# Transposes of small masked products by VectorE in place, and a new layout of the factors B

## The diff under test

- The masked products are laid out by sample: 32 columns for each sample, its 16 columns twice, first times -0.5, then times 0.5. The mask leaves them nonzero only in the diagonal 32 by 32 blocks.
- VectorE transposes each 32 by 32 block in place (`t_turn`, `td_turn`) into SBUF. TensorE's three transposes of a tile and the bank `t_bank` are gone; the splits into high and low parts read SBUF.
- The factors B are stored twice for each adapter and brought as 32 rows a sample into all 128 partitions, in one buffer for gate and up (`b_raw`) and another for down (`b_dn_raw`). ScalarE rounds all 128 partitions, VectorE's `split_rows` turns them in place into minus the high part in 16 rows and the low part in 16 rows of each sample.
- `adapt_down` of the previous tile comes ahead of the last dense group of a tile instead of behind it, and the addition to x (`h_sum`, `h_part`) moves ahead by one place in the orders of VectorE and ScalarE.
- `blocks` is laid over `stage`; each of the two B buffers is loaded again once its last reader of the tile before is done.

```diff
@@ -111,7 +111,8 @@
         stage = sb("stage", [P, 4, STAGE])
         a_raw = sb("a_raw", [P, 2, SAMPLES, AGU + AD])
-        b_raw = sb("b_raw", [P, BROW])
+        b_raw = sb("b_raw", [P, 2 * F])
+        b_dn_raw = sb("b_dn_raw", [P, H])
         b_gu = sb("b_gu", [P, 2, F], F32R)
         b_dn = sb("b_dn", [P, H], F32R)
         mix_raw = sb("mix_raw", [P, P])
...
@@ -125,16 +126,18 @@
         h_hi = sb("h_hi", [P, H], F32R)
         h_lo = sb("h_lo", [P, H], F32R)
         act_sb = sb("act_sb", [P, FC * P])
-        blocks = sb("blocks", [P, QUADS, BATCH, Q])
         at_hi = sb("at_hi", [P, 2, BATCH, P], F32R)
         at_lo = sb("at_lo", [P, 2, BATCH, P], F32R)
-        t_own = sb("t_own", [P, 2, 2, SR])
+        t_own = sb("t_own", [P, 2, SAMPLES, 2, RANK])
+        tt_raw = sb("tt_raw", [P, 2, P])
         tt_hi = sb("tt_hi", [P, 2, P], F32R)
         tt_lo = sb("tt_lo", [P, 2, P], F32R)
-        td_own = sb("td_own", [P, 2, SR])
+        td_own = sb("td_own", [P, SAMPLES, 2, RANK])
+        tdt_raw = sb("tdt_raw", [P, P])
         tdt_hi = sb("tdt_hi", [P, P], F32R)
         tdt_lo = sb("tdt_lo", [P, P], F32R)
-        own = sb("own", [P, SR])
+        own = sb("own", [P, SAMPLES, 2, RANK])
+        of_lo = sb("of_lo", [P, 1])
         ident = sb("ident", [P, P])
         idx = sb("idx", [2, indices.shape[1]], I32)
...
@@ -218,6 +220,7 @@
         slots = [stage[:, n, :] for n in range(4)]
+        blocks = stage[:, 0, :].rearrange("p (k c j) -> p k c j", k=QUADS, j=Q)
         at_raw = stage[:, 2:4, :].rearrange("p s (q c j) -> p s q c j", q=QUADS, j=Q)
         slots += [xr[:, n, :] for n in range(2)]
         a_flat = a_raw[:, 1].rearrange("p s n -> p (s n)")
...
@@ -237,9 +240,17 @@
         def piece_of(g, j, c):
             return (j * 2 + g) * HC + c
-        def b_half(tile):
-            return (slice(0, SR), slice(SR, P)) if tile.parity == 0 else (slice(SR, P), slice(0, SR))
+        def both(ap):
+            return ap.rearrange("p (s r) -> p s r", s=SAMPLES).unsqueeze(2).to_broadcast([P, SAMPLES, 2, RANK])
+        def flat(ap):
+            return ap.rearrange("p s d r -> p (s d r)")
+        def b_raw_cols(j):
+            return b_raw[:].rearrange("p (g f) -> p g f", g=2)[:, :, gu_cols(j)]
         def by_chunk(ap, n):
...
@@ -305,13 +312,21 @@
                                  ).then_inc(a_ld[tile.parity], 16)
             def load_b(tile, which, first=False):
-                if not first:
-                    sp.wait_ge(bd_done, tile.times(1, -1))
+                if not first:
+                    sp.wait_ge(b_done, tile.times(NS))
                 for s in range(SAMPLES):
-                    at = SR * tile.parity + RANK * s
-                    sp.dma_start(b_raw[at:at + RANK, :],
-                                 b_all[bass.ds(which[s], 1)].rearrange("a r n -> (a r) n")
-                                 ).then_inc(b_ld[tile.parity], 16)
+                    sp.dma_start(b_raw[2 * RANK * s:2 * RANK * (s + 1), :],
+                                 b_all[bass.ds(which[s], 1), :, 0:2 * F].rearrange("a r n -> (a r) n")
+                                 ).then_inc(b_ld, 16)
+            def load_b_down(tile, which, first=False):
+                if not first:
+                    sp.wait_ge(bd_done, tile.times(1))
+                for s in range(SAMPLES):
+                    sp.dma_start(b_dn_raw[2 * RANK * s:2 * RANK * (s + 1), :],
+                                 b_all[bass.ds(which[s], 1), :, 2 * F:].rearrange("a r n -> (a r) n")
+                                 ).then_inc(bd_ld, 16)
             def load_mix(tile, first=False):
                 which = [sp.value_load(idx[1:2, bass.ds(tile.times(SAMPLES, s), 1)], min_val=0,
...
@@ -381,7 +397,7 @@
             load_a(t0 + 1, of_t1, first=True)
             for n in range(GU_PIECES + 4, GU_PIECES + 8):
                 load_piece(n)
-            load_b(t0 + 1, of_t1, first=True)
+            load_b(t0 + 1, of_t1)
             for n in range(GU_PIECES + 8, len(pieces)):
                 load_piece(n)
             load_xt(t0 + 2)
...
@@ -392,6 +408,7 @@
             load_x(t0, first=True)
             load_a(t0 + 2, of_t2)
             load_b(t0 + 2, of_t2)
+            load_b_down(t0 + 1, of_t1)
             def step(i, more=True, head=False, tail=False):
...
@@ -412,6 +429,8 @@
                     get(i, 2)
                 if more:
                     load_b(i + 2, which)
+                if not tail:
+                    load_b_down(i + 1, adapters(i + 1))
                 store(i - 1)
             step(t0 + 1, head=True)
...
@@ -463,20 +482,16 @@
                 hi(a_down_to(wd_hi), a_down_from(tile)).then_inc(ad_hi_done, 1)
             def b_slice(tile, j, first=False):
-                half, _ = b_half(tile)
-                act.wait_ge(b_ld[tile.parity], tile.of_parity(16 * SAMPLES))
+                act.wait_ge(b_ld, tile.times(16 * SAMPLES, 16 * SAMPLES))
                 if not first:
                     act.wait_ge(up_mm, tile.times(NS, j + 1 - NS))
-                hi(b_gu[half, :, gu_cols(j)],
-                   b_raw[half, 0:2 * F].rearrange("p (g f) -> p g f", g=2)[:, :, gu_cols(j)]
-                   ).then_inc(b_hi_done, 1)
+                hi(b_gu[:, :, gu_cols(j)], b_raw_cols(j)).then_inc(b_hi_done, 1)
             def b_down(tile, first=False):
-                half, _ = b_half(tile)
-                act.wait_ge(b_ld[tile.parity], tile.of_parity(16 * SAMPLES))
+                act.wait_ge(bd_ld, tile.times(16 * SAMPLES, 16 * SAMPLES))
                 if not first:
                     act.wait_ge(d_mm, tile.times(1))
-                hi(b_dn[half, :], b_raw[half, BD0:]).then_inc(bd_hi_done, 1)
+                hi(b_dn[:], b_dn_raw[:]).then_inc(bd_hi_done, 1)
             def mix(tile, first=False):
                 act.wait_ge(mix_ld, tile.times(16 * SAMPLES, 16 * SAMPLES))
...
@@ -519,14 +534,15 @@
             def t_t(tile):
-                act.wait_ge(tt_mm, tile.times(1, 1))
-                hi(tt_hi[:], tt_ps).then_inc(tt_hi_done, 1)
+                act.wait_ge(tt_turned, tile.times(1, 1))
+                act.wait_ge(up_mm, tile.times(NS))
+                hi(tt_hi[:], tt_raw[:]).then_inc(tt_hi_done, 1)
             def td_t(tile, first=False):
-                act.wait_ge(tdt_mm, tile.times(1, 1))
+                act.wait_ge(tdt_turned, tile.times(1, 1))
                 if not first:
                     act.wait_ge(d_mm, tile.times(1))
-                hi(tdt_hi[:], tdt_ps).then_inc(tdt_hi_done, 1)
+                hi(tdt_hi[:], tdt_raw[:]).then_inc(tdt_hi_done, 1)
             def h_part(tile, first=False):
                 act.wait_ge(h_done, tile.times(1, 1))
...
@@ -593,8 +609,8 @@
                 if nxt:
                     b_slice(i + 1, 1)
                 act_t(i, 0)
+                h_part(i - 1, first=second)
                 silu(i, 2, second=second)
-                h_part(i - 1, first=second)
                 act_t(i, 1)
                 if nxt:
                     b_slice(i + 1, 2)
...
@@ -639,17 +655,19 @@
                 dve.wait_ge(ad_hi_done, tile.times(1, 1))
                 lo(a_down_to(wd_lo), a_down_from(tile), a_down_to(wd_hi)).then_inc(ad_done, 1)
+            def split_rows(dst, src):
+                return nc.vector.scalar_tensor_tensor(dst, src, of_lo[:, 0:1], dst.bitcast(F32), ALU.mult,
+                                                      ALU.subtract)
             def b_slice(tile, j):
-                half, other = b_half(tile)
                 dve.wait_ge(b_hi_done, tile.times(NS, j + 1))
-                lo(b_gu[other, :, gu_cols(j)],
-                   b_raw[half, 0:2 * F].rearrange("p (g f) -> p g f", g=2)[:, :, gu_cols(j)],
-                   b_gu[half, :, gu_cols(j)]).then_inc(b_done, 1)
+                split_rows(b_gu[:, :, gu_cols(j)], b_raw_cols(j)).then_inc(b_done, 1)
             def b_down(tile):
-                half, other = b_half(tile)
                 dve.wait_ge(bd_hi_done, tile.times(1, 1))
-                lo(b_dn[other, :], b_raw[half, BD0:], b_dn[half, :]).then_inc(bd_done, 1)
+                split_rows(b_dn[:], b_dn_raw[:]).then_inc(bd_done, 1)
             def mix(tile):
                 dve.wait_ge(mix_hi_done, tile.times(1, 1))
...
@@ -694,24 +712,39 @@
                 dve.wait_ge(t_mm, tile.times(1, 1))
                 if not first:
-                    dve.wait_ge(tt_mm, tile.times(1))
+                    dve.wait_ge(tt_turned, tile.times(1))
                 for g in range(2):
-                    last = nc.vector.tensor_tensor(t_own[:, g], twice(gu_ps[g][:, 0:SR]), twice(own[:]), ALU.mult)
+                    last = nc.vector.tensor_tensor(t_own[:, g], both(gu_ps[g][:, 0:SR]), own[:], ALU.mult)
                 last.then_inc(t_done, 1)
+            def t_turn(tile, first=False):
+                dve.wait_ge(t_done, tile.times(1, 1))
+                if not first:
+                    dve.wait_ge(tt_done, tile.times(1))
```

(69 more changed lines are left out.)

## What the kernel has to compute

```python
def lora_add(base, inp, A, B):
    t = jnp.einsum('bri,bni->bnr', A[idx], inp)            # "first product", rank 16
    return base + jnp.einsum('bor,bnr->bno', B[idx], t) * 0.5

gate = lora_add(x @ W_gate.T, x, A_gate, B_gate)           # W_gate, W_up: 1376 x 512
up   = lora_add(x @ W_up.T,   x, A_up,   B_up)
act  = silu(gate) * up
x = x + lora_add(act @ W_down.T, act, A_down, B_down)      # W_down: 512 x 1376
x = x + jnp.einsum('bct,bcd->bdt', x, weights[condition])  # c, d: 32
```

## Baseline

| | |
|---|---|
| time, median of 3 runs | 959.56 us |
| time of the profiled execution | 960.65 us |
| its span | 958.8 us |
| PE busy (matmuls) | 936.1 us, 98% |
| PE weight loads | 837.1 us, 87% |
| DVE busy | 508.3 us, 53% |
| ACT busy | 342.1 us, 36% |
| hardware DMA queue | 125.04 MB, 54.7% of 16 engines |
| chain that ended last | PE 94%, DMA 2%, DVE 2% |
| transposes of `t_own` (L836) | 64 matmuls, 271 ns each |
| transposes of `td_own` (L918) | 32 matmuls, 272 ns each |
| loads of B | 128 transfers of 204.0 KB |

### Profiler output for the unedited kernel

The page is one execution under the profiler, slowest core; times in us unless marked ns, Lnnn a source line. Parts: engine busy times, 40 slices in busy tenths (PEclk is TensorE's granted clock), DMA queues, the critical chain, the costliest instruction groups (busy, mean ns, idle before and its releaser), DMA issues.

```text
span 958.8 us, 16509 instructions
## 1 busy us (share of the span) xinstructions
PE 936.1 (98%) x5190; PEld 837.1 (87%) x5190; DVE 508.3 (53%) x837; ACT 342.1 (36%) x581; POOL 0.9 (0%) x7
## 2 busy tenths in 40 slices
PE   6889999999999999999999999999999999999998
PEld 5779888988889988889888889998889888889896
DVE  3854655454655454655555654545654545654543
ACT  4742334232334232333232333232433233433321
POOL 0000000000000000000000000000000000000000
PEclk9889999999999999999999999999999999999999
DMA  8866555456545456545556545566545556545522
GB/s 216 252 134 147 129 133 121 113 132 146 131 116 129 115 134 146 128 122 124 117 135 144 128 121 127 117 135 146 127 117 125 122 135 146 127 114 126 115 63 65
DMA packets 125668, 125.24 MB, mean 131 GB/s; under 512 B 51442, under 2 KB 102132, under 8 KB 123604
## 3 DMA queue, kind: packets, MB, share of 16 engines
q1 hardware_dynamic: 125652, 125.04, 54.7%
HBM read 94.50 MB, written 30.47 MB: 130 GB/s over the span
## 4 chain that ended last, share of the span: by engine, by line
PE 94%; DMA 2%; DVE 2%; SPq 1%; issue 1%; ACT 0%; ACTq 0%; DVEq 0%
PE d_banks L908 30%; PE gu_ps L859 17%; PE gu_ps L856 17%; PE gu_ps L857 17%; PE gu_ps L871 4%; PE gu_ps L873 4%; DMA b_raw<-in_b_all 1%; DMA stage<-in_w_down 1%; PE d_banks L927 1%; PE d_banks L929 1%; PE mix_ps L940 1%; PE t_bank L836 1%; PE mix_ps L939 1%; PE mix_ps L941 1%; DVE b_gu L622 1%
## 5 line engine op out<-in xcount | busy, mean ns | idle before, releaser
L856 PE MATMUL gu_ps<-wgu_hi,xt_hi 128*128 128x480 f32 x768 | 292.6, 381 | 3.6 <-DVE wgu_lo L622 1.9
L859 PE MATMUL gu_ps<-wgu_hi,xt_lo 128*128 128x480 f32 x768 | 292.4, 381 | 0.0
L857 PE MATMUL gu_ps<-wgu_lo,xt_hi 128*128 128x480 f32 x768 | 292.2, 380 | 0.0
L856 PEld LDWEIGHTS gu_ps<-wgu_hi,xt_hi 128*128 128x128 f32 x768 | 144.8, 189 | 27.4 <-DVE wgu_lo L622 2.7
L859 PEld LDWEIGHTS gu_ps<-wgu_hi,xt_lo 128*128 128x128 f32 x768 | 144.4, 188 | 23.1
L857 PEld LDWEIGHTS gu_ps<-wgu_lo,xt_hi 128*128 128x128 f32 x768 | 144.4, 188 | 22.9
L908 PE MATMUL d_banks<-wd_hi,at_hi 128*128 128x256 f32 (+2 forms) x704 | 157.7, 305 | 3.2 <-DVE wd_lo L622 0.6
L908 PE MATMUL d_banks<-wd_lo,at_hi 128*128 128x256 f32 (+2 forms) x704 | 152.7, 298 | 0.0
L908 PE MATMUL d_banks<-wd_hi,at_lo 128*128 128x256 f32 (+2 forms) x704 | 152.5, 298 | 0.0
L441 ACT ACTIVATE at_hi<-stage 128x512 fp32r<-128x512 f32 (+1 forms) x92 | 54.8, 596 | 245.5 <-DMA stage<-turned 245.2
L908 PEld LDWEIGHTS d_banks<-wd_hi,at_hi 128*128 128x128 f32 (+1 forms) x704 | 119.6, 190 | 17.4 <-issue 14.2
(11 more groups left out here) (65 smaller groups left out, 626.4 us busy)
## 6 DMA issues: line engine op xcount, KB each, us to landing
b_raw<-in_b_all SPq DMA_DIRECT2D x128, 204.0 KB, 6.0
a_raw<-in_a_all SPq DMA_DIRECT2D x128, 152.0 KB, 2.4
turned<-blocks SPq DMA_DIRECT2D x61, 256.0 KB, 2.4
stage<-turned SPq DMA_DIRECT2D x244, 64.0 KB, 1.9
xt_raw<-in_x_cols SPq DMA_DIRECT2D x32, 256.0 KB, 6.6
xr<-in_x_rows SPq DMA_DIRECT2D x32, 256.0 KB, 3.1
out<-xr SPq DMA_DIRECT2D x32, 256.0 KB, 6.8
turned<-blocks SPq DMA_DIRECT2D x31, 192.0 KB, 2.4
```

What stands on the lines that cost most here:

```text
L856: nc.tensor.matmul(ps, xt_hi[:, p, c, :], w_hi, start=(c == 0), stop=False)
L857: nc.tensor.matmul(ps, xt_hi[:, p, c, :], w_lo, start=False, stop=False)
L859: last = nc.tensor.matmul(ps, xt_lo[:, p, c, :], w_hi, start=False, stop=(j == 0 and c == HC - 1))
```

## On the chip

The edit cost 9.2% of the run time.

| | before | after |
|---|---|---|
| time, median | 959.73 us (4 runs) | 1048.03 us (4 runs) |
| ratio, 95% interval | | 1.092 [1.0904, 1.0937] |
| span of the profiled execution | 958.8 us | 1047.2 us |
| PE busy, share of the span | 936.1 us, 98% | 952.3 us, 91% |
| bytes on the hardware DMA queue | 125.04 MB | 151.79 MB |

What follows compares the result with a forecast made beforehand. The prediction took TensorE as the bound: 959.6 us, less 17.5 for transposes and stall over some 30 tiles, plus 3.5 at the start, gives 945.6; it forecast 946 us, between 941 and 953.

Steps and rivals of the forecast that it cites:

- TensorE bounds the kernel: Whole kernel: matmuls start one behind the other from tile to tile, so work removed from TensorE's order shortens the time.
- The new work falls on engines with room: VectorE gets two block transposes, 0.7 us together; the first stands 4 us ahead of its use; splits of B keep their time.
- In the steady part 27 MB more ride on queues about 55% busy: Steady part, DMA queues: the 27 MB more were given no cost in the sum.
- The transposes and the stall: TensorE, each tile: transposes 0.22 and 0.11 us, stall before the next down product about 0.25; together 0.58, some 17.5 over 30 tiles.
- The down adapter's low part comes in time: At adapt_down, the tightest place: VectorE ends the low part at 476.09, TensorE comes at about 476.4; expected to hold.
- The start costs 3.5 us: Kernel start, DMA 89% busy: B's first two loads grow 0.8 and 0.6 MB, 5.6 us, of which 3.5 on the path.
- The strongest way to the other side: Each tile waits 1 us more from delayed activations or late low part: about 975 us; chance of slower 0.04 overall.

## Looking back

### Why the prediction was wrong

The main cause of the slower time is SyncE's own stream of instructions. The change loads the down factors of B by four transfers of their own and reads their four indices a second time. That is 4.6 us more of SyncE in each tile. SyncE had stood waiting for VectorE only 1.9 us a tile (52.1 us between 100 and 900 us), so it became the bound: a tile went from 28.81 to 31.88 us, and 1048.03 us against 959.73 came out. Two kernels show it from both sides. With the change complete but the down factors brought in the same transfers as the others, so that SyncE's added work is gone, the kernel took 943.3 us. With that work alone put into the kernel before (B's loads split in two and the indices read again, same bytes), it took 1045.1 us. With the change complete, the four extra transfers kept and only the second readings left out, it took 981.5 us.

Point by point:

- **"TensorE bounds the kernel: from tile to tile its matmuls start one behind the other, so what leaves its order leaves the time."** True of the kernel before, where PE held 94% of the chain that ended last. It didn't hold for the kernel after, where PE held 10%. This is the step that failed: the sum was made of TensorE's terms and the start alone, and held no term for SyncE. What stood in its place was 3.1 us more a tile, set by SyncE.
- **The new work falls on engines with room.** So it did on VectorE: its two block transposes took 0.45 and 0.31 us, 0.76 against the estimated 0.7, and the splits of B's gate and up columns 1.17 us each instead of 1.11. SyncE's new work was not listed at all.
- **"In the steady part 27 MB more ride on queues about 55% busy."** The bytes were indeed harmless: the kernel with one transfer a sample moved them all, at 61.2%, in 943.3 us. But the question had two halves, what the DMA engines carry and what SyncE spends on issuing, and only the first was asked. The diff said what to ask (a new `load_b_down(i + 1, adapters(i + 1))` in each step). So did a wait of the trace before: SyncE waited for VectorE at the `put` (the store of the transposed activations) for 68.2 us in 56 times. That is its slack in front of VectorE over the whole run, small beside 4.6 us times 30.
- **The transposes and the stall, 0.58 us a tile.** Near the measured size, once SyncE doesn't bound: with one transfer a sample a tile takes 28.17 us instead of 28.81, 0.64 less, over 30 tiles 19.2 us. How much of it belongs to the transposes and how much to the stall was not run apart. In that kernel the down product follows the last adapter matmul 0.22 us later (504.31 to 504.53), where it was 0.46 before, so the stall is gone:

```profile
504.31 0.38 PE L910 MATMUL gu_ps<-b_gu,tt_lo 128*128 128x480 f32 x1
504.53 0.43 PE L945 MATMUL d_banks<-wd_hi,at_hi 128*128 128x256 f32 x2
```

- **The down adapter's low part comes in time.** With one transfer a sample it does. VectorE ends it at 528.13, and TensorE's `adapt_down` starts at 528.74; between 100 and 900 us TensorE waited for it once, 0.3 us. In the changed kernel it came late, 75.5 us of waiting in all, but only because VectorE stood behind SyncE. With `adapt_down` put back in its old place and SyncE's added work kept, the time stayed 1047.9 us. The two rows with one transfer a sample:

```profile
527.88 0.25 DVE L641 TENSOR_TENSOR tdt_lo<-tdt_raw,tdt_hi 128x128 fp32r<-128x128 f32 x1
528.74 0.28 PE L958 MATMUL d_banks<-b_dn,tdt_hi 128*128 128x256 f32 x1
```

- **The start costs 3.5 us.** With one transfer a sample the third group of mix loads is issued at 97.16 us, where before it was at 92.77: 4.4 us, somewhat more. 959.9 - 19.2 + 4.4 = 945.1 against 943.3 measured, so the forecast of 946 fits a kernel whose SyncE work had stayed the same.
- **The strongest way to the other side** was a delayed round trip of the activations, or a down adapter's low part that comes too late, by the doubled loads of B: 1 us a tile, 975 us. Both symptoms came: SyncE issued the `put` 3.6 us after the transpose had ended, and TensorE waited at `adapt_down`. But the bytes did not cause them (they were all moved in the kernel of 943.3 us too), it was the issuing and reading on SyncE, and the price was 3.1 us a tile and not 1.

By the Trainium skill, "DMA: Bandwidth & Descriptors", section "Issuing engines are not separate DMA queues", issuing from several engines at once "will only save the time on the sequencer it takes to initiate the DMA, which is usually small relative to the DMA itself". Here each was small too (0.51 us from one issue to the next), beside 6.1 us until the B load of 344 KB had landed; but the sum of all issues and readings of a tile was what set the time.

The measured length of a tile can be made up from SyncE's rows. 4.6 us of new work, less the slack that was used (1.9 down to 0.1 us a tile), plus 0.5 us because the waits for a `put` to land rose from 6.1 to 6.6 us a tile, make 3.3 us more a tile; 3.1 were measured. In the kernel before with its loads split, SyncE takes 6.95 us (501.54 to 508.49) where it took 2.68, no slack is left, and the waits for a `put` are 6.7 us a tile: 4.3 - 1.9 + 0.6 makes 3.0; 2.8 were measured. What stays open is why a `put` lands later. It does so without added bytes (loads split) and without added instructions on SyncE (one transfer a sample, 190.5 us between 100 and 900, 6.7 a tile) alike.

### What to carry to other kernels

Price each queue that issues transfers like any other engine: add up the issues, the readings of indices and the waits for landings of one period, and compare with the period of the bounding engine. A wait for a landing counts in full: 6.6 us of SyncE's 31.9 in each tile here. The wait of that queue for the engine that feeds it is its slack. When that wait is small, a transfer more in the loop costs time even with DMA engines half idle. What helped here was to widen an existing transfer (943.3 us); to keep the indices in registers rather than to read them again gave back a good part (981.5 us), but not all. A TensorE wait that appears just where a change moved matmuls is not yet the fault of the move: follow it one step further.

### What the runs showed of the hardware that was not expected

- Reading one index from `idx` into a register and making it usable cost SyncE about 0.65 us (readings at 506.21, 506.89, 507.53 and 508.16), more than issuing a transfer of 64 KB (0.51 us from one load of the down factors to the next). Taking four readings a tile away made a tile 31.88 - 29.57 = 2.31 us shorter.
- TensorE paid for a wait twice. After it had stood some 2.3 us at `adapt_down`, the granted clock was 0.50, the 1.2 GHz level, and dense matmuls started 0.40 us apart instead of 0.22, until about 526.1 us:

```profile
522.81 0.58 PE L954 MATMUL d_banks<-b_dn,tdt_hi 128*128 128x256 f32 x1 [2.26 <-DVE tdt_lo L638]
...
523.83 0.60 PE L889 MATMUL gu_ps<-wgu_hi,xt_hi 128*128 128x480 f32 x1
524.23 0.60 PE L890 MATMUL gu_ps<-wgu_lo,xt_hi 128*128 128x480 f32 x1
```

  The busy times by stretch, after (stretch, length, then PE, PEld, DVE, ACT, POOL, clock, DMA share, GB/s):

```profile
515.00:520.00 5.00, 5.00 (x25) 4.30 (x24) 3.25 (x5) 3.17 (x5) 0.00 (x0) 1.00 0.02 3
522.90:526.10 3.20, 3.20 (x10) 2.85 (x11) 2.17 (x3) 1.05 (x2) 0.00 (x0) 0.50 0.44 143
526.60:530.00 3.40, 3.40 (x22) 3.14 (x21) 1.33 (x3) 0.71 (x2) 0.00 (x0) 1.00 0.62 169
```

  The slower clock also makes PE busy time rise (952.3 us against 936.1) though 96 matmuls are gone. As TensorE held only 10% of the chain that ended last, this can have cost little more here; no run takes the slower clock away alone. The Trainium skill, "Perfetto Trace Analysis", section "Matmul Optimizations", says that the engine scales its power by utilization and that matmuls should run back-to-back; this trace agrees.
